# A graph-network kernel: the last layer gathers dst rows in src order by an index carried through an earlier permutation, and the node phases run in chunks

### What does this kernel compute?

```python
# layer 3
row, col = edge_index[0], edge_index[1]
z = concat([h[row], h[col]]) @ W1 + b1        # = (h @ W1[:32])[src] + (h @ W1[32:] + b1)[dst]
z = relu(batch_norm(z, gamma1, beta1))        # mean and variance over all edges
y = relu(batch_norm(z @ W2 + b2, gamma2, beta2))
out = segment_sum(y, row)
```

### Which lines change?

- `permute_ranked` (layer 1) carries `dst` as one more word of each permuted row, 38 words instead of 37, and no longer stores the positions; `unpack` writes that word to memory as the index `dst_s`.
- `permute` and the put of `tB` are gone. `tB` goes to a table, and `first_sums` gathers its rows by `dst_s`, 28 indirect DMAs a stage, double buffered, with the fill scans, the sum, the store and the sums of the norm in the same phase.
- The node phases, `mend_and_read` and `put_starts` become one phase each, in chunks of 16 columns; the set-up of the edge network moves into `node2`'s phase. The chunks of `finish` are stored as they come.
- `second_product` has four buffers where it had two and runs its transposes two groups ahead. `last_sums` works on half-size stages in four buffers, with 2 long scans a stage in a transposed layout in place of 32 short ones; GpSimd turns the result back.
- The set-up part of `node2` and the first phases (sort, softmax, weighted sums, edge network) are otherwise as before.

```diff
-def put_starts(nc, K, name, O, tile, W, fill, table, init):
-    with phase(nc, name) as ph:
-        s_put, s_tab, s_init = ph.sem("put"), ph.sem("tab"), ph.sem("init")
-        with nc.Block() as block:
-            @block.sync
-            def _(sp):
-                sp.dma_start(table.rearrange("(p c) w -> p (c w)", p=P), tile.rearrange("p c w -> p (c w)")).then_inc(s_tab, 16)
-                sp.wait_ge(s_tab, 16)
-            @block.gpsimd
-            def _(g):
-                for c in range(NC_):
-                    g.indirect_dma_start(fill, bass.IndirectOffsetOnAxis(ap=O.fill_i[:, c:c + 1], axis=0),
-                                         tile[:, c, :], None).then_inc(s_put, 16)
-                g.wait_ge(s_tab, 16)
-                g.indirect_dma_start(init, None, table, bass.IndirectOffsetOnAxis(ap=O.first_i[:], axis=0)).then_inc(s_init, 16)
-                g.wait_ge(s_put, 16 * NC_)
-                g.wait_ge(s_init, 16)
...
-                    sp.wait_ge(s_buf[k], i + 1)
-                    sp.dma_start(K.pos_i.rearrange("(p c) -> p c", p=P)[:, bass.ds((i * 2 + k) * SG, SG)], ix[k][:]).then_inc(s_pos[k], 16)
                     sp.wait_ge(s_put[k], (16 * SG) * i + 16 * SG)
-                    sp.wait_ge(s_pos[k], 16 * i + 16)
...
+                        st.did(v.tensor_copy(buf[k][:, :, W + 1], K.dst_f[:, bass.ds(col, SG)]))
...
-def permute(nc, K, name, O, fill, init, W, out):
-    with phase(nc, name) as ph:
...
-                        for j in range(SG):
-                            g.indirect_dma_start(out, bass.IndirectOffsetOnAxis(ap=ix[k][:, j:j + 1], axis=0),
-                                                 buf[k][:, j, :], None).then_inc(s_put[k], 16)
...
+                        v.tensor_copy(dst[:, bass.ds((i * 2 + k) * CH, CH)], inp[k][:, :, W - 1]).then_inc(s_dst, 1)
+                        v.tensor_copy(key[:, bass.ds((i * 2 + k) * CH, CH)], inp[k][:, :, W - 2]).then_inc(s_v[k], 1)
...
+                sp.wait_ge(s_dst, 2 * pairs + 2)
+                sp.dma_start(K.dst_s.rearrange("(p c) -> p c", p=P), dst[:]).then_inc(s_out, 16)
...
+def first_sums(nc, K, O, table, fill, init, out, stats):
...
+        G = Gather(nc, K, ph, table, D, K.dst_s)
+        a = [ph.sb(f"a{k}", [P, SG, D]) for k in range(2)]
...
+                def load(i, k, first=False):
+                    t = i * 2 + k
+                    G.load_index(sp, k, t)
+                    if not first:
+                        sp.wait_ge(s_scan, t)
+                    sp.dma_start(a[k][:].rearrange("p c w -> p (c w)"),
+                                 fill[0:EP, :].rearrange("(p c) w -> p (c w)", p=P)[:, bass.ds(t * (SG * D), SG * D)]).then_inc(s_in[k], 16)
+                def turn(i, k, more):
+                    t = i * 2 + k
+                    sp.wait_ge(s_z[k], i + 1)
+                    sp.dma_start(out.rearrange("(p c) w -> p (c w)", p=P)[:, bass.ds(t * (SG * D), SG * D)],
+                                 G.st[k][:].rearrange("p c w -> p (c w)")).then_inc(s_out[k], 16)
+                    if more:
+                        load(i + 1, k)
+                    sp.wait_ge(s_out[k], 16 * i + 16)
+                    sp.nop(nofuse=True)
+                    sp.wait_ge(s_pe, t + 2)
+                    sp.sem_inc(G.s_free[k], 1)
...
+                def turn(i, k, first):
+                    col = (i * 2 + k) * SG
+                    v.wait_ge(s_in[k], 16 * i + 16)
+                    for c in range(D):
+                        st.did(v.tensor_tensor_scan(a[k][:, :, c], O.keep[:, bass.ds(col, SG)], a[k][:, :, c],
+                                                    init[:, c:c + 1] if first else a[1 - k][:, SG - 1, c:c + 1], ALU.mult, ALU.add))
+                    st.settle()
+                    v.sem_inc(s_scan, 1)
+                    v.wait_ge(G.s_rows[k], (16 * SG) * i + 16 * SG)
+                    st.step(v.tensor_tensor(G.st[k][:], a[k][:], G.st[k][:], ALU.add))
+                    v.sem_inc(s_z[k], 1)
...
+        rT = [ph.sb(f"rT{k}", [P, 512]) for k in range(4)]
...
+        pt = [ph.ps(f"pt{k}", [P, 512]) for k in range(4)]
+        py = [ph.ps(f"py{k}", [P, 512]) for k in range(4)]
...
+                transposes(0, 0)
+                transposes(0, 1)
+                with pe.Fori(0, pairs - 1) as i:
+                    for n in range(G14):
+                        transposes(*later(i, n + 2))
+                        product(i, n)
...
 def last_sums(nc, K, O, yT, coef, out):
+    HB, NBUF = CB // 2, 4
+    NH = EC // HB
+    W = HB * D
+    quads = NH // NBUF
...
+                def run(i, j):
+                    n = i * NBUF + j
+                    v.wait_ge(s_cv, 2 * n + 4)
+                    v.wait_ge(s_ca, 2 * n + 4)
+                    for h in range(2):
+                        f = slice(h * D // 2, (h + 1) * D // 2)
+                        x = acc[j][:, f, :].rearrange("p f c -> p (f c)")
+                        v.wait_ge(s_keep, 2 * n + h + 1)
+                        st.step(v.tensor_tensor(acc[j][:, f, 0], acc[j - 1][:, f, HB], keep[h][:, :, 0], ALU.add))
+                        v.tensor_tensor_scan(x, keep[h][:].rearrange("p f c -> p (f c)"), x, 0.0, ALU.mult, ALU.add).then_inc(s_acc, 1)
+                    v.wait_ge(s_acc, 2 * n + 4)
...
+                        g_.tensor_copy(row[j % 2][:], acc[j][:, :, 1:].rearrange("p f c -> p c f")).then_inc(s_row, 1)
...
+NCH_ = 16
+NCHUNKS = [(a, min(a + NCH_, NC_)) for a in range(0, NC_, NCH_)]
...
+class NodeRows:
+    def gpsimd(self, g):
+        S, O = self, self.O
+        g.indirect_dma_start(S.row[:], None, S.rows, bass.IndirectOffsetOnAxis(ap=O.mend_i[:], axis=0)).then_inc(S.s_row, 16)
+        g.wait_ge(S.s_mended, 1)
+        g.indirect_dma_start(S.rows, bass.IndirectOffsetOnAxis(ap=O.mend_i[:], axis=0), S.row[:], None).then_inc(S.s_back, 16)
+        g.wait_ge(S.s_back, 16)
+        for q, (a, b) in enumerate(NCHUNKS):
+            for c in range(a, b):
+                g.indirect_dma_start(S.out[:, c, :], None, S.rows,
+                                     bass.IndirectOffsetOnAxis(ap=O.last_i[:, c:c + 1], axis=0)).then_inc(S.s_out[q], 16)
+    def arrived(self, eng, q):
+        a, b = NCHUNKS[q]
+        eng.wait_ge(self.s_out[q], 16 * (b - a))
...
+class Starts:
+    def gpsimd(self, g):
+        S = self
+        for q, (a, b) in enumerate(NCHUNKS):
+            g.wait_ge(S.s_done, q + 1)
+            for c in range(a, b):
+                g.indirect_dma_start(S.fill, bass.IndirectOffsetOnAxis(ap=S.O.fill_i[:, c:c + 1], axis=0),
+                                     S.tile[:, c, :], None).then_inc(S.s_put, 16)
+        g.wait_ge(S.s_tab, 16)
+        g.indirect_dma_start(S.init, None, S.table, bass.IndirectOffsetOnAxis(ap=S.O.first_i[:], axis=0)).then_inc(S.s_init, 16)
+        g.wait_ge(S.s_put, 16 * NC_)
+        g.wait_ge(S.s_init, 16)
...
+                for q, (a, b) in enumerate(NCHUNKS):
+                    NR.arrived(v, q)
+                    safe_reciprocal(v, st, K.o_d, R[:, a:b, D:D + 1], rec[:, a:b, :], 1, a, b)
+                    st.step(v.tensor_tensor(R[:, a:b, 0:D], R[:, a:b, 0:D], rec[:, a:b, :].to_broadcast([P, b - a, D]), ALU.mult))
+                    st.step(v.tensor_tensor(X[:, a:b, :], X[:, a:b, :], R[:, a:b, 0:D], ALU.add))
+                    LN.vector(v, st, q)
+                    v.sem_inc(bp.s_h, 1)
+                    st.did(v.tensor_copy(K.t1[:, a:b, 0:D], K.H[:, a:b, :]))
+                    bp.vector(v, q)
+                    v.wait_ge(s_h, bp.blocks(q)[-1] + 1)
+                    st.settle()
+                    v.sem_inc(T.s_done, 1)
 
...
+def node3(nc, K, rows, R, fill, table, init, table_b):
...
+                for q in range(len(NCHUNKS)):
+                    NR.arrived(v, q)
+                    add_sums(v, st, K, K.o_d, R, q)
+                    LN.vector(v, st, q)
+                    v.sem_inc(bp.s_h, 1)
+                    bp.vector(v, q)
+                    v.wait_ge(s_h, bp.blocks(q)[-1] + 1)
+                    v.sem_inc(T.s_done, 1)
...
+                for q in range(len(NCHUNKS)):
+                    NR.arrived(v, q)
+                    add_sums(v, st, K, K.o_s, R, q)
+                    v.sem_inc(s_x, 1)
...
-            mend_and_read(nc, K, "ms2", K.o_d, rowsS2, D, K.ends[:, 0:D], ALU.add, R[:])
-            K.tA, K.tB = lsb("tA", [P, NC_, D]), lsb("tB", [P, NC_, D])
-            node3(nc, K, R[:])
-            put_starts(nc, K, "psB", K.o_d, K.tB[:], D, fill_d32, tabB, K.init[:, 0:D])
-            permute(nc, K, "pm3", K.o_d, fill_d32, K.init[:, 0:D], D, perm3)
-            put_starts(nc, K, "psA", K.o_s, K.tA[:], D, fill_s32, tabA, K.init[:, 0:D])
+            K.tA, K.tB = lsb("tA", [P, NC_, D])[:], lsb("tB", [P, NC_, D])[:]
+            node3(nc, K, rowsS2, R[:], fill_s32, tabA, K.init[:, 0:D], tabB)
...
-            first_sums(nc, K, K.o_s, fill_s32, K.init[:, 0:D], perm3, zrows, stats[:])
```

(205 more changed lines are left out.)

847 lines of the change are left out of this document (419 added, 428 removed).

### What did one profiled run look like?

The page is one execution under the profiler, slowest core; times in us unless marked ns, Lnnn a source line. Parts: engine busy times, 40 slices in busy tenths (PEclk is TensorE's granted clock), DMA queues, the critical chain, the costliest instruction groups (busy, mean ns, idle before and its releaser), DMA issues. The chain is left out here.

```text
span 11805.6 us, 100299 instructions
## 1 busy us (share of the span) xinstructions
PE 4278.4 (36%) x23132; PEld 2355.3 (20%) x23132; DVE 6594.2 (56%) x15724; ACT 2705.1 (23%) x5376; POOL 7862.9 (67%) x7705
## 2 busy tenths in 40 slices
PE   3556770001333333100029999999300000001741
PEld 2445550001222222100023333333100000000221
DVE  7998880243555555289428999999411111111764
ACT  0002220140111111037306666666200000000230
POOL 4777777575777777759747777777467777775003
PEclk9999999999999999999999999999655555555975
DMA  6524442151222222336412222222001111111752
GB/s 251 159 29 105 112 106 27 48 147 44 66 64 64 67 65 66 125 117 238 139 28 37 41 38 41 41 38 41 16 25 26 27 26 26 26 27 68 274 200 95
DMA packets 803515, 938.47 MB, mean 79 GB/s; under 512 B 578623, under 2 KB 692599, under 8 KB 777497
## 3 DMA queue, kind: packets, MB, share of 16 engines
q1 hardware_dynamic: 530438, 499.32, 14.4%
q0 software_dynamic: 236544, 178.09, 7.2%
q10 hardware_dynamic: 36336, 259.29, 5.8%
HBM read 509.11 MB, written 438.97 MB: 80 GB/s over the span
## 5 line engine op out<-in xcount | busy, mean ns | idle before, releaser
L505 POOL DMA_INDIRECT net_g_st<-tab,net_g_ix x1568 | 1651.7, 1053 | 521.5 <-issue 498.5
L505 POOL DMA_INDIRECT sort_g_st<-table_rows,sort_g_ix x1568 | 1479.9, 944 | 635.9 <-issue 510.1
L1178 POOL DMA_INDIRECT perm<-pm_buf,pm_ix x1568 | 1520.8, 970 | 526.3 <-issue 496.5
L1235 POOL DMA_INDIRECT perm<-pm_buf,pm_ix x1568 | 1502.5, 958 | 516.9 <-issue 495.7
L1569 DVE TENSOR_TENSOR net_pr<-net_pp,net_hk 128x1024 f32<-128x1024 f32 x1176 | 1411.4, 1213 | 188.0 <-PE net_pp L1675 117.0
L1220 DVE TENSOR_TENSOR_SCAN pm_buf<-keep_d,pm_buf,pm_in 128x28 f32<-128x28 f32 x1792 | 327.0, 260 | 1621.8 <-DMA pm_ix<-pos_i 1621.4
L452 PE MATMUL pm_rk_look<-pm_rk_run_sb,pm_rk_oh_hi_t 98*128 98x128 f32 x1568 | 571.2, 488 | 1183.9 <-DVE pm_rk_before L409 1168.7
L1675 PE MATMUL net_pp<-net_fT,wall 32*128 32x512 f32 x4704 | 900.4, 646 | 29.2 <-DVE net_pr L1569 27.1
L1979 PE MATMUL z_p<-z_zz,z_one 128*1 128x448 f32 x2 | 1.7, 928 | 2293.0 <-DVEq L1936 2293.0
L1684 PE MATMUL net_py<-net_pr,sel 128*32 128x512 f32 x4704 | 765.6, 613 | 0.7 <-ACT net_o L1825 0.7
L452 PEld LDWEIGHTS pm_rk_look<-pm_rk_run_sb,pm_rk_oh_hi_t 98*128 98x128 f32 x1568 | 411.2, 323 | 1264.6 <-DVE pm_rk_before L409 1262.9
(11 more groups left out here) (450 smaller groups left out, 11920.2 us busy)
## 6 DMA issues: line engine op xcount, KB each, us to landing
rowsS<-ws_row SPq DMA_DIRECT2D x56, 1848.0 KB
fill_d<-sort_zero ACTq DMA_DIRECT2D x17, 3136.0 KB
sort_rk_krow<-key_rows ACTq DMA_DIRECT2D x56, 896.0 KB
pm_rk_krow<-key_rows ACTq DMA_DIRECT2D x56, 896.0 KB
perm<-pm_buf,pm_ix POOLq DMA_INDIRECT x3136
unpack_in<-perm SPq DMA_DIRECT2D x8, 3626.0 KB
ws_in<-perm SPq DMA_DIRECT2D x56, 518.0 KB
fill_s<-sort_zero ACTq DMA_DIRECT2D x9, 3136.0 KB
```

The costliest lines, as they stand in the source:

```text
L505: g.indirect_dma_start(S.st[k][:, j, :], None, S.table, bass.IndirectOffsetOnAxis(ap=S.ix[k][:, j:j + 1], axis=0)).then_inc(S.s_rows[k], 16)
L1178: g.indirect_dma_start(out, bass.IndirectOffsetOnAxis(ap=ix[k][:, j:j + 1], axis=0), buf[k][:, j, :], None).then_inc(s_put[k], 16)
L1235: g.indirect_dma_start(out, bass.IndirectOffsetOnAxis(ap=ix[k][:, j:j + 1], axis=0), buf[k][:, j, :], None).then_inc(s_put[k], 16)
```

### How long did it take before?

| what | value |
|---|---|
| median of 3 runs | 11822.39 us (11820.95 to 11822.52) |
| profiled execution, its own time | 11807.24 us |
| its span | 11805.6 us |
| GpSimd (POOL) busy | 7862.9 us (67%) |
| VectorE (DVE) busy | 6594.2 us (56%) |
| TensorE matmul (PE) busy | 4278.4 us (36%) |
| DMA engines, mean over the 16 | 79 GB/s |
| `first_sums`: its first and last Square on ScalarE start at | 10893.79 and 11098.38 us |
| stretch 11070 to 11370 us (mostly `second_product`): PE, DVE, ACT busy | 195.41, 162.34, 141.53 us |
| stretch 11370 to 11660 us (mostly `last_sums`): PE, DVE, ACT busy | 85.23, 226.99, 47.56 us |

### What was expected?

GpSimd's indirect DMAs were taken to bound the large phases, whose times add. Gains of 20 + 235 + 135 + 200 + 90 + 50 - 10 = 720 us gave 11100 us, range 10980 to 11230.

### Did it help?

Run time went down by 6.4%.

| | before | changed |
|---|---|---|
| median of 4 runs | 11822.45 us (11820.95 to 11831.36) | 11070.89 us (11064.98 to 11074.53) |
| span of the profiled execution | 11805.6 us | 11072.6 us |

The ratio is 0.9362, 95% interval 0.9346 to 0.9379: the changed kernel is 6.4% faster. 733 us of span are gone between the two profiled executions and 752 us between the medians, because the profiled execution of the kernel before (11807.24 us) was 15 us faster than the median of its runs.

A forecast was written before the change was run, and what follows sets the result against it.

The forecast's parts named there:

- GpSimd's indirect DMAs bound the large phases, and phases add up: Where the change acts, GpSimd's indirect DMAs were taken to bound the large phases; barriers separate phases, so their times add.
- The new gathers take 1990 us and 10 us of tail, and 20 us are gained on the permutation: Layer 3: as many gathers replace the permutation's 2019 us, at 1990 us plus 10 us of tail, worth 20 us.
- The old fill and sum phase, 235 us by its 14 stages, goes under the gathers: Layer 3: the separate fill and sum phase, about 235 us, was to lie under the new gathers.
- The put of `tB`, 135 us, falls away: Layer 3: puts of 93.9 us, 29.6 us and some 12 us at a phase start disappear, 135 us.
- Node work goes under gathers and puts, 200 us: Node phases: all but the first or last chunk is hidden, 190 us back, and 10 in the last phase.
- The last sums give 90 us: Last sums, 273.4 us and bound by VectorE, were to fall to 180 us with 56 scans of 114 us, 90 back.
- The second product gives 50 us, since it keeps 195 us of TensorE work, and less if it starts at the low clock: Second product, about 250 us: deeper pipelining over 195 us of TensorE work gives 50 us, less at a low starting clock.
- Carrying `dst` costs 10 us: Unpacking: the extra word carried for dst was to cost some 10 us.
- The way to the other side, gathers slowed by a crowded `dst` to 1.8 us: New gather phase: memory-limited gathers at 1.8 us, not 1.27, add 830 us, giving 11930 us; slower overall had chance 0.03.

### Why the prediction came out right, and which terms were off

The forecast was 11100 us, from 10980 to 11230; measured were 11070.89 us. The main cause of the gain is the new route of layer 3: with the old route put back and all else changed, the kernel took 11426.3 us, 371 us more than the changed kernel. (The changed kernel wasn't run beside it; its time there is taken as 0.9362 of the 11808 us of the kernel before, to about 20 us, and so in the next two.) With the node phases of all 98 columns in one chunk again the kernel took 190 us more, and with the old second product and last sums 149 us more.

The total came nearer than its terms. The forecast added 20 + 235 + 135 + 200 + 90 + 50 - 10 = 720 us. In the same order the traces have -19 + 251 + 136 + 231 + 87 + 62 + 0 = 748 us. That the term of the gathers was 39 us too high hardly shows, since the node work, the hidden phase, the second product and the carried word each came out 10 to 31 us better: in part that is luck.

- **GpSimd's indirect DMAs bound the large phases, and phases add up.** Right. The three parts undone one at a time give 371 + 190 + 149 = 710 of the 753 us gained on that chip, and the 40 us that the node phases kept with one chunk are of the size of the rest. Nothing that one part gave was taken back in another.
- **The new gathers take 1990 us and 10 us of tail, and 20 us are gained on the permutation.** This term missed, in sign too: the new phase took 2038 us against 2019 of the permutation. In a phase of their own the gathers took 1479.2 + 512.5 = 1992 us, as forecast. With the fill and sum beside them they took 2029 us. 38 of the 1568 gathers took 1.4 to 1.9 us in place of 0.945, 32 us in all, because VectorE's sum of 128x896 had started just before them; with that sum left out the gathers fell from 1516.7 to 1481.4 us and none took over 1.1 us. (The other 3 to 4 us are not the sum's: the first phase's gathers, which the change left alone, were 3 us slower in that trace too. Two more kernels with this gather phase as it is had 1513.8 and 1508.1 us.) The step took VectorE's short scans for the whole of its work in the phase, and passed over the sum that moved in with them. The Trainium skill, "SBUF — State Buffer", section "Who interferes with whom", says that a VectorE instruction with two inputs in SBUF contends with a GpSimd instruction that reads SBUF. Both inputs of this sum are in SBUF and the trace agrees, with 0.87 us of delay under a sum of 1.09 us. The edge network agrees too: of 650 gathers that began inside a product with one input in PSUM none took over 0.96 us, of 66 inside a product with both inputs in SBUF 65 took over 1.05. The same section reports that such a sum didn't stall a DMA, and infers that GpSimd's work on descriptors leaves it room; the gathers here, which take their row numbers from a tile in SBUF, were stalled, and the measurement decides. The short scans also read two SBUF tiles, 128x28 each, and with the sum left out the gathers beside them took 1481.4 us, against 1479.2 with nothing beside them: instructions of 0.26 us cost next to nothing.
- **The old fill and sum phase, 235 us by its 14 stages, goes under the gathers.** Right in kind. Its 14 stages make 220 us by the 15.7 us between two Squares; the rest was an allowance for its ends, and it was 251 us in the kernel before. With the gathers in a phase of their own and the fill and sum after them the kernel took 204 us more, which is 260 us for that phase less what the gathers gain alone and less the 20 us tail of the last stage.
- **The put of `tB`, 135 us, falls away.** Right: with the old route put back, it was 135 us.
- **Node work goes under gathers and puts, 200 us.** Right in kind, somewhat too small: the traces have 61 + 104 + 53 + 13 = 231 us in the four node phases. With one chunk of 98 columns 203 us of waits came back and the time rose by 190 us. The forecast had left one chunk of each phase exposed and had nothing for the merging, which by subtraction gave about 40 us more. In layer 3 the first put follows the last gather by 0.30 us, so no part of the node work is exposed at that point.
- **The last sums give 90 us.** 87 measured; 56 long scans took 115.2 us, 114 forecast.
- **The second product gives 50 us, since it keeps 195 us of TensorE work, and less if it starts at the low clock.** 62 measured, for a reason that the step had wrong: the stretch with 195 us also holds the end of the fill and sum phase. The second product alone had 156.8 us of TensorE work in 250 us, and 141.0 in the changed kernel's 189, so TensorE's work was no floor at 195. With the old second product put back behind a gather phase with a granted clock of 0.56 it took 252 us, against 250 in the kernel before, so the clock is no part of it.
- **Carrying `dst` costs 10 us.** Nothing was seen of it. From layer 1's first permuted write to the first load of its weighted sums it took 2276.7 to 2277.5 us in three kernels that carry `dst`, and 2278.2 us in the one that doesn't, on the same chip. The trace of the changed kernel has 2281 us there, but it is also 8 us longer in the edge network, where nothing was changed.
- **The way to the other side, gathers slowed by a crowded `dst` to 1.8 us.** It didn't happen: 943 ns a gather by `dst`, 944 by `src`. No row had stood behind the 1.8 us.

### What carries over to other kernels?

When an indirect DMA costs the same to read as to write (943 against 958 ns for 128 rows here), choose the side whose result can be used in the same phase: the gain is not in the DMA but in the work that goes under it and in the phases that are no longer needed. Phases joined by barriers around a queue-bound engine are worth chunking, and the test is the gap at the seam: 0.3 us in place of 50 to 106. When work is moved under a GpSimd-bound phase, look at each VectorE instruction that comes with it, not at its total: here 61 us of sums cost 32 us of gathers, while 1792 short scans, 324 us of work, cost about 2 us.

### What was not expected of the hardware?

- A VectorE sum of two SBUF tiles (128x896, 1.09 us) stretched the indirect gather that started 0.08 us after it from 0.94 to 1.82 us; beside ScalarE's Square, four matmuls and a store of the same tile a gather kept its 0.94 us.
- The sum holds only a gather that starts under it. One that had run for 0.76 us when the sum started kept its 0.95 us, and four that began 0.04 us after the sum kept theirs, while the sum took 1.16 us in place of 1.09.
- A product with one input in PSUM held up none of 650 gathers that began inside it; one with both inputs in SBUF held up 65 of 66.
- The price of an indirect gather of 128 rows of 128 bytes doesn't depend on how crowded the rows are: 943 ns by the skewed `dst`, 944 ns by the uniform `src` (there with rows of 132 bytes).
